# Moving the starts of buffers in SBUF in a cross-attention and feed-forward kernel

**Profile.** One profiled execution on the slowest core, in us unless ns is written; L12 is line 12 of the kernel. 1 busy time (PEld: TensorE's weight loads), 2 busy tenths in 40 slices (PEclk: granted clock), 3 DMA queues, 4 the chain that ended last, 5 costly groups with the idle time before them and its releaser, 6 DMA issues.

```text
span 326.1 us, 7455 instructions
## 1 busy us (share of the span) xinstructions
PE 312.1 (96%) x2807; PEld 285.9 (88%) x2807; DVE 196.9 (60%) x397; ACT 191.5 (59%) x533; POOL 183.2 (56%) x226
## 2 busy tenths in 40 slices
PE   7899888999999799999999999999999999999995
PEld 3577777988889798998999998998999999999995
DVE  3648768876969456767866556867865232332232
ACT  2585798888796225658664415657665215666630
POOL 3576897596967611455548611455558413556640
PEclk9999999999999999999999999999999999999999
DMA  5827264657442301122131301122132202233002
GB/s 135 277 37 227 65 168 111 176 159 193 142 139 73 123 2 64 34 88 65 45 97 41 123 2 64 34 77 60 63 96 80 83 2 98 73 89 96 2 0 66
DMA packets 30674, 29.14 MB, mean 89 GB/s; under 512 B 12976, under 2 KB 19504, under 8 KB 30640
## 3 DMA queue, kind: packets, MB, share of 16 engines
q1 hardware_dynamic: 29552, 28.54, 30.0%
q10 hardware_dynamic: 1088, 0.13, 0.3%
HBM read 26.56 MB, written 2.10 MB: 88 GB/s over the span
## 4 chain that ended last, share of the span: by engine, by line
PE 76%; DVE 12%; ACT 6%; issue 3%; DMA 1%; POOL 1%; SPq 1%; DVEq 0%; POOLq 0%; ACTq 0%
PE f_ps L515 14%; PE f_ps L516 13%; PE f_ps L517 13%; PE f_ps L534 7%; PE f_ps L535 7%; PE f_ps L536 7%; ACT w_raw L836 3%; PE s_ps L471 2%; PE s_ps L483 2%; DVE max L664 2%; DVE e L676 2%; PE s_ps L486 1%; PE s_ps L350 1%; PE s_ps L359 1%; DMA e<-mask_dram 1%
## 5 line engine op out<-in xcount | busy, mean ns | idle before, releaser
L515 PE MATMUL f_ps<-xn_hi,w_hi 128*128 128x256 f32 x448 | 128.8, 287 | 4.2 <-issue 2.6
L516 PE MATMUL f_ps<-xn_hi,w_lo 128*128 128x256 f32 x448 | 126.5, 282 | 0.0
L517 PE MATMUL f_ps<-xn_lo,w_hi 128*128 128x256 f32 x448 | 126.5, 282 | 0.0
L966 POOL TENSOR_TENSOR w_lo<-w_raw,w_hi 128x512 fp32r<-128x512 f32 x78 | 100.3, 1292 | 35.6 <-DVE w_hi L717 35.5
L836 ACT ACTIVATE w_raw<-w_raw,scl 128x128 f32<-128x128 f32 x344 | 107.2, 390 | 1.4 <-DMA w_raw<-w_dram 1.4
L515 PEld LDWEIGHTS f_ps<-xn_hi,w_hi 128*128 128x128 f32 x448 | 84.8, 189 | 11.5 <-issue 10.5
L516 PEld LDWEIGHTS f_ps<-xn_hi,w_lo 128*128 128x128 f32 x448 | 84.3, 188 | 0.0
L517 PEld LDWEIGHTS f_ps<-xn_lo,w_hi 128*128 128x128 f32 x448 | 84.1, 188 | 0.0
L998 POOL TENSOR_TENSOR h_lo<-h,h_hi 128x256 fp32r<-128x256 f32 x56 | 41.3, 737 | 66.6 <-ACT h_hi L873 64.3
L694 DVE SCALAR_TENSOR_TENSOR tg<-th,f_ps 128x256 f32<-128x256 f32 x56 | 23.5, 419 | 73.9 <-ACT th L864 73.9
L534 PE MATMUL f_ps<-h_hi,w_hi 128*128 128x256 f32 x224 | 64.2, 287 | 0.0
(11 more groups left out here) (129 smaller groups left out, 313.4 us busy)
## 6 DMA issues: line engine op xcount, KB each, us to landing
w_raw<-w_dram SPq DMA_DIRECT2D x87, 256.0 KB, 2.7
xs<-xr_dram SPq DMA_DIRECT2D x8, 256.0 KB, 4.1
out_dram<-xs SPq DMA_DIRECT2D x8, 256.0 KB, 2.2
kt<-kd_dram SPq DMA_DIRECT2D x28, 32.0 KB, 2.6
vp<-vd_dram SPq DMA_DIRECT2D x16, 16.0 KB, 2.5
e<-sel_dram SPq DMA_DIRECT2D x2, 64.0 KB, 2.7
kt<-kd_dram ACTq DMA_DIRECT2D x4, 32.0 KB, 3.1
e<-mask_dram SPq DMA_DIRECT2D x1, 128.0 KB, 3.9
```

The lines of the kernel that those rows point to most:

```text
L515: pe.matmul(dst, w_hi[:, ring, kind, o, :], xn_hi[:, b % 2, o, :], start=(o == 0), stop=False)
L516: pe.matmul(dst, w_lo[:, ring, kind, o, :], xn_hi[:, b % 2, o, :], start=False, stop=False)
L517: last = pe.matmul(dst, w_hi[:, ring, kind, o, :], xn_lo[:, b % 2, o, :], start=False, stop=(o == OCTS - 1))
L966: pool.tensor_tensor(w_lo[:, slot, kind, :, :], w_raw[:, kind, k % RAW, :, :], w_hi[:, slot, kind, :, :].bitcast(F32), ALU.subtract).then_ ...
```

**Timings so far.**

| | before |
|---|---|
| median of three runs | 328.09 us (327.92 to 328.26) |
| the profiled execution: its own time | 328.14 us |
| its span in the trace | 326.1 us |
| TensorE matmuls busy | 312.1 us (96%), 2,807 instructions |
| TensorE weight loads busy | 285.9 us (88%) |
| VectorE, ScalarE, GpSimd busy | 196.9, 191.5, 183.2 us |
| DMA | 29.14 MB, mean 89 GB/s |

**Task.**

```python
def reference(x, ctx_1024, mask_SxS2_ff0, w1, w1_scale, w3, w3_scale, w2, w2_scale):
    # x [4, 256, 512], ctx [4, 64, 128], w1 and w3 [1792, 512], w2 [512, 1792]
    x = x + _L0_xattn_ref(_layernorm(x, axis=-1), ctx_1024, ctx_1024, 0, mask_SxS2_ff0)
    x = x + _L0_ffn_ref(_layernorm(x, axis=-1), w1, w1_scale, w3, w3_scale, w2, w2_scale)
    return x

    # in _L0_ffn_ref
        g = linear_dsv3(xf, w1, w1_scale)
        u = linear_dsv3(xf, w3, w3_scale)
        h = jax.nn.silu(g) * u
        y = linear_dsv3(h, w2, w2_scale)
```

**Modification.** Two buffers, `rows` and `tops` (1,024 bytes of each partition each), are declared ahead of the feed-forward tokens instead of behind them. Two stretches that nothing uses are declared as well: `free_x`, 4,192 bytes, ahead of the tokens, and `free_w`, 192 bytes, ahead of the weights. `xn_hi` and `xn_lo` then start at a multiple of 64 bytes, and the weights (`w_raw`, `w_hi`, `w_lo`) and the buffers declared behind them (`th`, `tg`, `h`, `h_hi`, `h_lo`) at 32 bytes behind a multiple. No instruction changes.

```diff
         x_tok = sb("x_tok", [P, 2, D])
         xn = sb("xn", [P, OCTS, S])
+
+        rows = sb("rows", [P, S])
+
+        tops = sb("tops", [P, 2, 4, 4, 8])
+
+        mask_sums = tops[:, :, :, :, :].rearrange("p j r k z -> p (j r k z)")
+
+
+        sb("free_x", [P, 1048])
         xn_hi = sb("xn_hi", [P, 2, OCTS, S], F32R)
         xn_lo = sb("xn_lo", [P, 2, OCTS, S], F32R)
 
         max2 = sb("max2", [P, 2, 32])
         maxs = sb("maxs", [P, 32])
-
-        tops = sb("tops", [P, 2, 4, 4, 8])
-
-        mask_sums = tops[:, :, :, :, :].rearrange("p j r k z -> p (j r k z)")
         e = sb("e", [P, 3, 4, S])
...
         inv = sb("inv", [P, 2 * TB, 2])
-
-        rows = sb("rows", [P, S])
         att = sb("att", [P, ATTS, S])
 
         scl = sb("scl", [P, CHUNKS, 3, OCTS])
+        sb("free_w", [P, 48])
         w_raw = sb("w_raw", [P, 3, RAW, OCTS, P])
         w_hi = sb("w_hi", [P, RING, 3, OCTS, P], F32R)
         w_lo = sb("w_lo", [P, RING, 3, OCTS, P], F32R)
```

**Effect.** Change in run time: -0.35%.

| | before | after |
|---|---|---|
| median of 17 runs each | 328.02 us (327.63 to 328.49) | 326.61 us (326.41 to 328.11) |
| ratio to before, 95% interval | | 0.9965 (0.9957 to 0.9973) |
| the profiled execution: its own time, its span | 328.14, 326.1 us | 326.41, 324.5 us |
| matmuls busy | 312.1 us | 309.8 us |

What follows compares the result with a forecast made beforehand. The prediction took TensorE to set the time; token matmuls gaining 1.1 us and gated ones losing 0.5 gave 0.6 us net, with weights 32 behind left unknown. It named 327.7 us, range 323.5 to 329.3.

Steps and rivals of the forecast that it cites:

- TensorE bounds the kernel here: Where the change acts, TensorE sets the time: 76% of the last chain, busy all 37.00 us from 285 to 322 us.
- nothing but the time of single instructions can change: Only starts of buffers move; no instruction, byte, wait or order is added or removed.
- a few nanoseconds on some 2,000 matmuls decide: In each of 2,016 matmuls 13 ns are not streaming; small parts of that would move the time.
- the cause that was priced: Streamed operand's place within 64 bytes: 1,344 token matmuls gain 1.1 us, 672 gated ones lose 0.5, 0.6 us net.
- the likeliest of three outcomes: Whole kernel within 0.2% of before, chance 0.42; faster by over 0.2% had 0.38, slower by over 0.2% had 0.20.
- the reading of the kernel before as a trial of places: Feed-forward matmuls before: tokens from 32 behind took 120.0 ns, gated values from a multiple 119.2, both against weights on a multiple.
- The named unknown: Weights 32 behind, not shown by the trial: 5 us would go if a fifth of 13 ns per matmul were theirs.
- The way to slower: A 512-byte weight row from 32 behind touches nine 64-byte pieces instead of eight; 1 ns per matmul would give 330.1 us.

**Why the time fell in the range and the cause was another.**

**Main cause.** The 1,344 matmuls that stream tokens became faster, from 120.1 ns between starts to 118.1 (110 to 244 us) and 118.7 (from 244 us), because the weights, and all buffers behind them, lie at another distance from the tokens. The distance from `xn_hi` to `w_hi` went from 49,312 to 47,456 bytes: the tokens moved by 6,240 bytes, the weights by only 4,384. What counts of it, up to a multiple of 2,048, is the 192 bytes of the stretch ahead of the weights. With those 192 bytes alone in the kernel before (distance 49,504) the ratio to before was 0.9962 (0.9947 to 0.9977) with tokens at 118.09 and 118.67 ns; the change has 0.9965 (0.9957 to 0.9973), 118.06 and 118.67. The change without them (distance 47,264) took 328.12 us, ratio 0.9999 (0.9988 to 1.0009), with tokens at 120.06 ns. From the first to the last of the 56 steps the change gained 1.19 us on the kernel before, those 192 bytes alone 1.21, and the change without them 0.06, by the starts of VectorE's gate instruction. Where three token matmuls in a row ran while VectorE, ScalarE and GpSimd did nothing, which is so nine times in each trace from 244 us, their pace still fell from 120.4 to 118.4 ns, so the gain doesn't need those engines.

**The place within 64 bytes does nothing by itself.** Shifting tokens, weights and gated values together by 32 bytes gave each the place that the change gives it, and left the distances: 328.06 us, ratio 0.9999 (0.9990 to 1.0007), tokens at 120.06 ns.

**The distance from tokens to weights is not all.** With tokens alone moved by 32 bytes, and with weights alone moved by 32, that distance is the same (49,344 bytes), but from 244 us the tokens ran at 117.79 and 113.93 ns. And when the gated values alone were moved by 32 bytes in the changed kernel, the tokens went from 118.06 and 118.67 ns to 118.54 and 119.73.

**The gated values** kept their distance to the weights in the change (114,688 bytes), and their pace with it: 119.37 ns before and 119.32 after from 110 to 244 us, though 119.27 and 119.73 behind. Behind 244 us they took 119.27 to 119.52 ns in the three layouts with slow tokens and 119.73 to 120.00 in the three with faster ones, all six at this same distance: their loss goes along with the tokens' gain. When the gated values were moved 32 bytes further from the weights in the changed kernel, they went to 117.08 ns and the kernel to 325.86 us.

All profiled layouts by distance, as its remainder by 128 bytes, one way to sort them (high weights' start less that of the streamed operand; paces from 110 to 244 us / from 244 us):

| remainder | tokens, ns | gated values, ns |
|---|---|---|
| 0 | | 119.2 to 119.7 / 119.3 to 120.0 (six layouts) |
| 32 | 120.06 / 120.00 to 120.10 (three layouts) | |
| 64 | 117.45 / 117.79 and 116.85 / 113.93 | |
| 96 | 118.06 / 118.67, 118.09 / 118.67 and 118.54 / 119.73 | 117.65 / 117.52 and 117.08 / 116.76 |

**The steps of the prediction.**

- That TensorE bounds the kernel here, that nothing but the time of single instructions can change, and that a few nanoseconds on some 2,000 matmuls decide: held. The time, 326.61 us, lies in the forecast range of 323.5 to 329.3, but by the width of that range and not by the cause that was priced: it is 1.1 us below the named 327.7, and a time within 0.2% of before, forecast as the likeliest of three outcomes, didn't come.
- The step that failed is the reading of the kernel before as a trial of places. Tokens stood 32 bytes behind a multiple of 64 and gated values on one, at nearly the same pace, and from that the forecast priced the place of the streamed operand: 0.8 ns gained for each token matmul, the same lost for each gated one, 0.6 us net. The two products differ in the distance to the weights as well (49,312 and 114,688 bytes, remainders 32 and 0), and both of those happen to be slow. In its place: tokens gained 2.0 and 1.4 ns, gated values lost nothing from 110 to 244 us and 0.46 ns behind, and what brought the gain is the 192 bytes that moved the weights against the tokens; the shift of all buffers by 32 bytes, with the same places, brought none (tokens at 120.06 ns).
- The named unknown, weights 32 bytes behind a multiple, worth 5 us if a fifth of the surplus over streaming came from it, isn't the cause either: with the weights so placed, nothing was gained when all buffers were shifted together by 32 bytes (328.06 us), nor in the change without its 192 bytes (328.12 us). The weights moved alone by 32 bytes did bring about 4 us (324.11 us, against 328.2 for the kernel before beside it, ratio 0.9881 with an interval of 0.9867 to 0.9895); that changes both distances, from the tokens and from the gated values.
- The way to slower, that weights 32 behind touch one more piece of 64 bytes each: the same two runs show no cost, ratio 0.9999 in both. The time forecast for it, 330.1 us, also lay outside the forecast's own range.

**Where the rest of the pace went.** 2.0 ns on the 576 token matmuls of steps 14 to 38 are worth 1.15 us, and the lead over the kernel before, read at the gate instruction of each step, grew by 0.51 there. TensorE's idle time from 110 to 244 us grew from 0.61 to 0.93 us, as it came sooner to waits on the attention and the gate. I didn't split what is left further. In the last 15 steps, with no attention in between, the paces and the lead agree: 0.43 us worked out, 0.41 measured.

**What stays open.** Why the distance matters: the trace shows weight loads running while other matmuls stream (from 285 to 322 us before, both are busy for all of the 37.00 us), but no run here takes the two reads apart, and none moves the weights against the tokens without moving them against other buffers too. The period, 128 or another divisor of 2,048 bytes, is open; only that 2,048 bytes are nothing is shown, by two pairs of layouts. So is why two layouts with the same distance from tokens to weights differ by 3.9 ns, and why the pace of one differs between stretches, 116.85 and 113.93 ns in the fastest.

**What to carry to other kernels.**

Where matmuls run back to back and each reloads its weights, the pace can depend on how far the streamed buffer lies from the weights, and so a buffer added or resized between them can move the time by as much as a per cent (324.11 to 328.12 us here). Read the pace of each product from starts in the trace, and where TensorE sets the time, try a few free stretches of 32 to 192 bytes between the two buffers and measure each: no rule found here gives the pace from the distance alone. When two products of one kernel are compared as a trial of one property, list first what else differs between them.

**What the hardware showed that was not expected.**

One instruction stream ran at 113.9 to 120.1 ns for each matmul of 256 columns, by the places of its buffers alone. The Trainium skill, "TensorE: Matmul & The Clock Gate", section "Wait — 56ns, not 53.3ns?", takes the column count over 2.4 GHz and about 2.5 ns more for warm bf16 matmuls back to back; by that page 256 columns would be 106.7 ns of streaming and 109.2 ns in all, an estimate. No run here shows that pace in these float32r matmuls: the measured paces lie 7 to 13 ns above the 106.7, and here they decide.

The faster layouts lost their clock now and then. Of 45 runs of the change and the four other layouts with faster tokens, ten had a mean granted clock of 0.992 to 0.995; of 63 runs of the kernel before and the two layouts with its paces, timed beside them, none was below 0.998. With the weights alone moved, the two runs at 0.995 took 324.67 and 324.31 us, the two at 1.000 took 323.73 and 323.92. Why the faster layouts should meet this more often, no run here shows.
